# Grouped attention: key sums by 64 columns of ones, a 256-wide inverse, normalisation and output moved, V blocks regrouped

**Profile.** One profiled execution on the slowest core, in us unless ns is written; L12 is line 12 of the kernel. 1 busy time (PEld: TensorE's weight loads), 2 busy tenths in 40 slices (PEclk: granted clock), 3 DMA queues, 4 the chain that ended last, 5 costly groups with the idle time before them and its releaser, 6 DMA issues. The chain is left out here.

```text
span 5573.7 us, 95075 instructions
## 1 busy us (share of the span) xinstructions
PE 4920.9 (88%) x31384; PEld 3667.6 (66%) x31384; DVE 3625.5 (65%) x5212; ACT 3238.2 (58%) x4943; POOL 2589.8 (46%) x1723
## 2 busy tenths in 40 slices
PE   6999999999997799699899969767999999999987
PEld 5777676777766577455555559545777677667766
DVE  5777777777774344567666646235777777777764
ACT  5676767676662455355555620336677676767662
POOL 3666666676661233111111132003666676666661
PEclk9999999999998899699999979887999999999998
DMA  1000000000000000222222200101000000000000
GB/s 51 7 1 8 7 1 7 7 1 7 1 1 16 25 0 0 44 41 41 41 45 38 28 32 0 74 30 35 7 1 7 7 1 7 7 7 1 1 1 30
DMA packets 35067, 93.58 MB, mean 17 GB/s; under 512 B 12896, under 2 KB 22368, under 8 KB 33504
## 3 DMA queue, kind: packets, MB, share of 16 engines
q1 hardware_dynamic: 34656, 88.47, 7.2%
HBM read 55.80 MB, written 2.10 MB: 10 GB/s over the span
## 5 line engine op out<-in xcount | busy, mean ns | idle before, releaser
L1028 ACT ACTIVATE L_attn_probs<-L_attn_ps_s,L_attn_bias_now 128x512 f32<-128x512 f32 x1664 | 1093.8, 688 | 312.0 <-PE L_attn_ps_s L776 284.7
L739 POOL TENSOR_TENSOR L_attn_sums<-L_attn_sums,L_attn_probs 128x1024 f32<-128x1024 f32 x512 | 1224.7, 2392 | 103.8 <-POOL L_attn_sums L739 80.7
L930 DVE TENSOR_TENSOR L_attn_ps_x<-L_attn_probs,L_attn_ps_x 128x512 f32<-128x512 f32 x1408 | 978.0, 695 | 259.8 <-ACT L_attn_probs L1028 209.8
L942 DVE TENSOR_TENSOR L_attn_probs<-L_attn_probs,L_attn_ps_x 128x3072 f32<-128x3072 f32 (+2 forms) x384 | 933.7, 2460 | 85.9 <-PE L_attn_ps_x L825 85.9
L1034 ACT ACTIVATE L_attn_probs<-L_attn_probs 128x3072 f32<-128x3072 f32 (+2 forms) x384 | 774.7, 2051 | 122.9 <-DVE L_attn_probs L942 121.2
L774 PE MATMUL L_attn_ps_s<-L_attn_g_hi,L_attn_ctx_hi 128*128 128x512 f32 x1664 | 730.9, 439 | 125.6 <-ACT L_attn_probs L1028 93.0
L812 PE MATMUL L_attn_ps_u<-L_attn_probs,L_attn_v_sb 128*64 128x256 f32 (+1 forms) x6656 | 776.9, 384 | 0.0
L1564 ACT ACTIVATE L_cross_probsT<-L_cross_ps_st 128x512 f32<-128x512 f32 (+1 forms) x832 | 491.3, 597 | 367.9 <-PE L_cross_ps_st L1308 338.6
L775 PE MATMUL L_attn_ps_s<-L_attn_g_lo,L_attn_ctx_hi 128*128 128x512 f32 x1664 | 668.6, 402 | 0.0
L776 PE MATMUL L_attn_ps_s<-L_attn_g_hi,L_attn_ctx_lo 128*128 128x512 f32 x1664 | 667.0, 401 | 0.0
L1446 DVE TENSOR_REDUCE L_cross_part<-L_cross_ps_s 128x1 f32<-128x804 f32 x512 | 498.2, 992 | 242.5 <-PE L_cross_ps_s L1295 236.5
(11 more groups left out here) (288 smaller groups left out, 9218.4 us busy)
## 6 DMA issues: line engine op xcount, KB each, us to landing
L_cross_kx<-A SPq DMA_DIRECT2D x256, 100.5 KB, 2.8
L_attn_ctx_in<-in_ctxT SPq DMA_DIRECT2D x16, 804.0 KB, 4.4
memory_ctx<-in_ctx SPq DMA_DIRECT2D x8, 832.0 KB, 6.0
Bw<-in_ctxT SPq DMA_DIRECT2D x8, 804.0 KB, 4.4
memory_ctxT<-in_ctxT SPq DMA_DIRECT2D x8, 804.0 KB, 4.4
A<-in_L_mlp_w SPq DMA_DIRECT2D x4, 1024.0 KB, 6.0
X<-in_x SPq DMA_DIRECT2D x1, 2048.0 KB, 8.5
L_norm_wq<-in_L_w_wq SPq DMA_DIRECT2D x2, 1024.0 KB, 7.6
```

The costliest lines, as they stand in the source:

```text
L739: pool.tensor_tensor(both, both, p[:, k:k + 2, :], ALU.add).then_inc(added_up, 1)
L930: dve.tensor_tensor(high[:, :] if k == KT - 1 else ps_x[:, :], tile, ps_x[:, :], ALU.max).then_inc(maxed, 1)
L942: dve.tensor_tensor(s, s, ps_x[:, :].unsqueeze(1).to_broadcast([P, count, W]), ALU.subtract).then_inc(shifted, 1)
L1028: act.activation(probs[j % 2][:, k, :], ps_s[(KT * j + k) % 4][:, :], ACT.Identity, bias=bias_now[:, k:k + 1]).then_inc(taken, 1)
```

**Starting point.**

| What | Value |
|---|---|
| Time, median of 3 runs | 5564.36 us (5559.66 to 5569.71) |
| Profiled execution, its own time | 5575.49 us |
| Its span | 5573.7 us |
| Mean granted TensorE clock | 0.947 |
| TensorE busy | 4920.9 us (88%) |
| VectorE busy | 3625.5 us (65%) |
| ScalarE busy | 3238.2 us (58%) |
| GpSimd busy | 2589.8 us (46%) |

**Reference program.**

```python
qn = layernorm(x, ln_q_g, ln_q_b)
q = qn @ Wq * scale
kv = media @ Wkv
k, v = jnp.split(kv, 2, axis=-1)
q, k, v = (split_heads(q), split_heads(k), split_heads(v))
sim = jnp.einsum('bhid,bhjd->bhij', q, k)
neg_inf = jnp.finfo(sim.dtype).min
sim = jnp.where(media_mask[:, None, None, :], sim, neg_inf)
attn = jax.nn.softmax(sim, axis=-1)
out = jnp.einsum('bhij,bhjd->bhid', attn, v)
out = out.transpose(0, 2, 1, 3).reshape(x.shape[0], x.shape[1], INNER)
attn_out = out @ Wo
x = x + jnp.tanh(attn_gate) * attn_out
```

**Patch.** The key sums are taken with 64 columns of ones as the stationary operand, so each comes out already spread over the 64 partitions of its head; the reciprocal is taken of the whole 128 x 256 tile, straight from PSUM. The separate spreading by TensorE and the copy by ScalarE are gone. The normalisation follows the reciprocal at the end of a slot, and the output matmuls stand behind score tile 4 of the next. No slot makes more than three V blocks behind its scores: the one that stood ahead of the first value matmuls is dropped there, slots 1, 2, 4 and 6 make one behind score tile 8, and ScalarE copies the third block of a slot in the scoring loop of the next, behind tile 2.

```diff
@@ -604,10 +604,10 @@
     PV_RUNS = [range(0, 3), range(3, KT)]
     assert HG == 2 and NJ == 8 and V_PARTS == 7 and (NJ * KT) % 4 == 0
 
-    FILLS_IN_LOOP = {0: {2: (0, 0), 5: (0, 1), 8: (0, 2)}}
-    FILLS_BEHIND = [[(0, 3), (0, 4), (0, 5), (0, 6)]] + [[(1 + j // 2, f) for f in ((3, 4, 5, 6) if j % 2 else (0, 1, 2))]
-                                                        for j in range(NJ - 2)] + [[]]
-    FILL_ORDER = [f for j in range(NJ) for f in list(FILLS_IN_LOOP.get(j, {}).values()) + FILLS_BEHIND[j]]
+    FILLS_IN_LOOP = [{2: (0, 0), 5: (0, 1), 8: (0, 2)}, {8: (0, 6)}, {8: (1, 3)}, {}, {8: (2, 3)}, {}, {8: (3, 3)}, {}]
+    FILLS_BEHIND = [[(0, 3), (0, 4), (0, 5)]] + [[(1 + j // 2, f) for f in ((4, 5, 6) if j % 2 else (0, 1, 2))]
+                                                 for j in range(NJ - 2)] + [[]]
+    FILL_ORDER = [f for j in range(NJ) for f in list(FILLS_IN_LOOP[j].values()) + FILLS_BEHIND[j]]
     assert FILL_ORDER == [(i, f) for i in range(NJ // 2) for f in range(V_PARTS)]
 
     with Phase(nc, name) as ph:
@@ -618,7 +618,7 @@
         pads = ph.sb("pads", [P, KT])
         bias = ph.sb("bias", [P, B * KT])
         bias_now = ph.sb("bias_now", [P, KT])
-        ones = ph.sb("ones", [P, 2])
+        ones = ph.sb("ones", [P, width])
         ident_r = ph.sb("ident_r", [P, P], F32R)
         x_hi = ph.sb("x_hi", [P, 2, Q], F32R)
         x_lo = ph.sb("x_lo", [P, 2, Q], F32R)
@@ -633,7 +633,6 @@
         tops = ph.sb("tops", [P, 4], F32R)
         sums = [ph.sb(f"sums{i}", [P, 2, W]) for i in range(2)]
         v_sb = [ph.sb(f"v_sb{i}", [P, KT, 2 * P]) for i in range(2)]
-        inv = ph.sb("inv", [P, 4])
         inv_rows = ph.sb("inv_rows", [P, Q])
         u_sb = ph.sb("u_sb", [P, Q])
         ps_s = [ph.ps(f"ps_s{i}", [P, BANK]) for i in range(4)]
@@ -670,8 +669,6 @@
         pv_done = ph.sem("pv_done")
         sums_made = ph.sem("sums_made")
         inverted = ph.sem("inverted")
-        inv_spread = ph.sem("inv_spread")
-        inv_copied = ph.sem("inv_copied")
         u_ready = ph.sem("u_ready")
         out_made = ph.sem("out_made")
         x_added = ph.sem("x_added")
@@ -828,18 +825,10 @@
 
             def take_sums(J, j):
                 pe.wait_ge(added_up, ADDS * (J + 1))
-                for t in range(4):
-                    ins = pe.matmul(ps_m[:, 2 * t:2 * t + 2], sums[j % 2][:, 0, t * P:(t + 1) * P], ones[:, :], start=True, stop=True)
+                for i in range(HG):
+                    ins = pe.matmul(ps_m[i * width:(i + 1) * width, 0:Q], ones[:, :], sums[j % 2][:, 0, i * Q:(i + 1) * Q],
+                                    start=True, stop=True)
                 ins.then_inc(sums_made, 1)
-
-            def spread_inverse(J):
-                pe.wait_ge(inverted, J + 1)
-                for qt in range(2):
-                    for i in range(HG):
-                        ins = pe.matmul(ps_m[i * width:(i + 1) * width, qt * P:(qt + 1) * P],
-                                        inv[:, 2 * i + qt:2 * i + qt + 1].to_broadcast([P, width]), st.ident[:, :],
-                                        start=True, stop=True)
-                ins.then_inc(inv_spread, 1)
 
             def output(J, j):
                 pe.wait_ge(u_ready, J + 1)
@@ -853,6 +842,7 @@
                 started = not (first and j == 0)
                 finishing = not (first and j < 2)
                 ending = last and j == NJ - 1
+                fills_in_loop = FILLS_IN_LOOP[j]
                 pe.wait_ge(g_ready, J + 1)
                 if j == 0:
                     pe.wait_ge(ctx_ready, b + 1)
@@ -860,15 +850,11 @@
                     if k % 2 == 0 and (started or k > 2):
                         pe.wait_ge(taken, KT * J + (k - 2 if k < KT - 1 else k - 3))
                     scores(j, k)
-                    if k == 6 and finishing:
-                        spread_inverse(J - 2)
-                    if k == 10 and finishing:
+                    if k == 4 and finishing:
                         output(J - 2, (j - 2) % NJ)
-                    if k in FILLS_IN_LOOP.get(j, {}):
-                        make_v(b, FILLS_IN_LOOP[j][k])
+                    if k in fills_in_loop:
+                        make_v(b, fills_in_loop[k])
                 fills = list(FILLS_BEHIND[j])
-                if fills:
-                    make_v(b, fills.pop(0))
                 if started:
                     pe.wait_ge(exped, NG * J)
                     pe.wait_ge(v_taken, FILLS * b + V_PARTS * ((j - 1) // 2 + 1))
@@ -907,14 +893,12 @@
             drive(pe, slot)
 
             J = J_ALL
-            spread_inverse(J - 2)
             output(J - 2, NJ - 2)
             pe.wait_ge(exped, NG * J)
             for run in range(2):
                 pv(NJ - 1, run)
             pe.wait_ge(x_added, J - 1)
             take_sums(J - 1, NJ - 1)
-            spread_inverse(J - 1)
             output(J - 1, NJ - 1)
 
         @block.vector
@@ -954,10 +938,10 @@
 
             def invert(J):
                 dve.wait_ge(sums_made, J + 1)
-                dve.reciprocal(inv[:, :], ps_m[:, 0:8].rearrange("p (t c) -> p t c", c=2)[:, :, 0]).then_inc(inverted, 1)
+                dve.reciprocal(inv_rows[:, :], ps_m[:, 0:Q]).then_inc(inverted, 1)
 
             def normalise(J):
-                dve.wait_ge(inv_copied, J + 1)
+                dve.wait_ge(inverted, J + 1)
                 dve.tensor_tensor(u_sb[:, :], ps_u[:, 0:Q], inv_rows[:, :], ALU.mult).then_inc(u_ready, 1)
 
             def add(J, b):
@@ -978,8 +962,6 @@
                 ending = last and j == NJ - 1
                 for k in range(KT):
                     running_max(J, j, k)
-                    if finishing and k == 8:
-                        normalise(J - 2)
                 if finishing:
                     add(J - 2, b if j >= 2 else b - 1)
                 highest(J)
@@ -993,6 +975,7 @@
                 shift(J, j, 2)
                 if started:
                     invert(J - 1)
+                    normalise(J - 1)
                 if j == 1 and finishing:
                     take_statistics(J - 2, b - 1)
 
@@ -1050,14 +1032,11 @@
                 act.wait_ge(ctx_loaded, 16 * b + 16)
                 act.activation(ctx_hi[:, 0:S_EVEN], ctx_in[:, :], ACT.Copy).then_inc(ctx_hi_ready, 1)
 
-            def copy_inverse(J):
-                act.wait_ge(inv_spread, J + 1)
-                act.activation(inv_rows[:, :], ps_m[:, 0:Q], ACT.Copy).then_inc(inv_copied, 1)
-
             def slot(b, j, first, last):
                 J = NJ * b + j
                 finishing = not (first and j < 2)
                 ending = last and j == NJ - 1
+                fills_in_loop = FILLS_IN_LOOP[j]
                 if finishing:
                     act.wait_ge(added_up, ADDS * (J - 1))
                     act.sem_inc(act_passed, 1)
@@ -1066,31 +1045,24 @@
                     act.sem_inc(act_passed, 1)
                 for k in range(KT):
                     take_scores(b, J, j, k)
-                    if k == 6 and finishing:
-                        copy_inverse(J - 2)
-                    if k in FILLS_IN_LOOP.get(j, {}):
-                        take_v(b, FILLS_IN_LOOP[j][k])
+                    if k == 2 and j > 0 and FILLS_BEHIND[j - 1]:
+                        take_v(b, FILLS_BEHIND[j - 1][2])
+                    if k in fills_in_loop:
+                        take_v(b, fills_in_loop[k])
                 if j == NJ - 1 and not last:
                     context_high(b + 1)
-                fills = list(FILLS_BEHIND[j])
-                for _ in range(2):
-                    if fills:
-                        take_v(b, fills.pop(0))
+                if FILLS_BEHIND[j]:
+                    take_v(b, FILLS_BEHIND[j][0])
                 if not ending:
                     g_high(J + 1)
-                if fills:
-                    take_v(b, fills.pop(0))
-                exponential(J, j, 0)
-                if fills:
-                    take_v(b, fills.pop(0))
-                exponential(J, j, 1)
-                exponential(J, j, 2)
+                if FILLS_BEHIND[j]:
+                    take_v(b, FILLS_BEHIND[j][1])
+                for n in range(NG):
+                    exponential(J, j, n)
 
             context_high(0)
             g_high(0)
             drive(act, slot)
-            copy_inverse(J_ALL - 2)
-            copy_inverse(J_ALL - 1)
 
 def narrow_attention_phase(nc, st, io, name, heads, width):
 
```

**Outcome.** The kernel now needs 4.1% less time.

The changed kernel takes 5336.82 us (median of 4 runs, 5331.3 to 5340.46) against 5567.03 us for the kernel before: a ratio of 0.9587, 95% interval 0.957 to 0.9603, so 230 us or 4.1% less. The profiled execution has a span of 5335.6 us beside 5573.7 us.

The account below looks back on a forecast made before the run. No single engine was taken to bound a slot, but a chain through TensorE, ScalarE and VectorE. Terms 130 + 25 - 20 + 77 - 10 gave about 202 us saved, so 5362 us, range 5310 to 5450.

Parts of the forecast that it names:

- the slot is a chain through all engines: Grouped attention stages, 128 slots of 24 to 25 us: no single engine bounds a slot, though TensorE is busiest.
- The loop gives back 1.0 us a slot: Scoring loop: VectorE's stretch from first to last maximum, 11.15 us, shrinks by some 1.0 us per slot, 130 us in all.
- the charge for the V copy that enters the loop: Scoring loop: about 0.5 us for the V copy, set against thirteen maxima at 0.74 us, 9.6 us.
- The stall between the exponentials: Four slots of eight: ScalarE waits 1.00 us for a V block and copies it 0.38 us; moving it saves 77 us.
- 0.4 us for the block ahead of the value matmuls: Ahead of the first value matmuls: dropping the V block frees about 0.4 us in half the slots, 25 us.
- 0.3 us back for the second copy: Scoring loops of four slots in eight: the second V copy takes about 0.3 us back, 20 us.
- The loop's two terms together: Scoring loop: the 130 us given back, less the 20 us for the second V copy.
- The wide reciprocal just fits: Before the first maximum: reciprocal estimated at 1.75 us, 2.2 us with the normalise, fits VectorE's 2.28 us idle time.
- The 10 us taken off: Before the first maximum: 10 us deducted from the gain for overflow of the reciprocal and normalise.
- The way to a slower kernel that was named: Reciprocal from PSUM over 4 us delays every slot's first maximum by 2 us: near 5600 us; chance of slower 0.05.
- The 64-column sums cost TensorE no more: Key sums on TensorE: the 64-column sums cost no more than the old ones.
- A faster kernel was the right side: Whole kernel: chance of faster 0.93, same 0.02, slower 0.05.

**Why the prediction was right, and where it was off.**

The forecast was 5362 us, from a sum of 202 us; measured were 5336.8 us and 230 us. A slot is one batch and two heads, j = 0 to 7; 128 slots in the two stages.

**The main cause.** The change takes two separate waits out of the slots. The larger is in the scoring loop: with the V blocks put back where they had been, so that only the sums, the inverse and their place were new, the kernel took 5386.7 us, 181 us less than before. The smaller is between the exponentials, where ScalarE stood for a V block in half the slots: the V blocks moved alone took the kernel to 5463.7 us, 104 us less. They share about 50 us. Within the loop, most is the *place* of the normalise and the output, not the matmuls that are gone. Before, the output matmuls and the wait ahead of them stood behind score tile 10, near the end of the loop, and left a gap of 1.43 us in VectorE's maxima; behind tile 4 a gap of 0.27 us is left in slots 3, 5 and 7. With the new sums and V blocks but normalise and output left late, the gap was 1.43 us again, TensorE's wait ahead of the output was 1.24 us in slots 3, 5 and 7 where it had been 0.58 us, and the kernel took 5427.3 us, 90 us more than with the whole change.

**That the slot is a chain through all engines and no engine's busy time sets it**: right. VectorE worked 233 us more and the kernel was 230 us faster.

**The loop gives back 1.0 us a slot, 130 us, with VectorE as its limit**: right in its mechanism, too small. From the first maximum to the end of the last, slots 3, 5 and 7 went from 11.13 to 9.68 us, 1.45 us less, with 0.27 us of gaps left. The term was mis-sized by the charge for the V copy that enters the loop: 0.5 us was put down for it, and with the V blocks put back, without that copy, the same stretch took 9.68 us as well, so it cost nothing there. TensorE's wait for VectorE's last maximum rose too, from 5.3 to 41.4 us in all, but it was 29.1 us with the V blocks alone and 7.8 us with the sums and places alone, so it rose mostly with the V blocks and is no sign of the shorter loop.

**The stall between the exponentials, in which ScalarE waits for a V block and copies it, 1.2 us in 64 slots, 77 us**: right. With the V blocks moved alone, slots 4 and 6 went from 25.2 to 23.8 us, and slots 3 and 5, which had no stall, from 23.9 to 23.5 us: 1.4 against 0.4 us. With all but the V blocks changed, the stall was there again and slots 4 and 6 were 1.2 us longer than 3 and 5.

**0.4 us for the block ahead of the value matmuls, 25 us**: right in size where it applied. With the V blocks moved alone slot 3 went from 23.94 to 23.53 us; slot 1, where a second block enters the loop, gained only 0.06 us.

**0.3 us back for the second copy, 20 us**: too small with the new sums. It made the maxima 0.27 us longer in slot 6 while the old sums stood, and with the new ones 0.67 us in slots 4 and 6, 0.39 us in slot 1 and 0.24 us in slot 2, about 32 us in all. The loop's two terms together, 130 - 20 = 110 us, compare with 1.16 us in 128 slots, 148 us.

**The wide reciprocal just fits, at 1.75 us estimated**: right in the outcome. It took 1.756 us; the forecast's own rows, 180 ns and 6 ns for each further column, give 1.69 us and not 1.75 us. The 2.28 us of room were read in one slot; it was 3.31 us in slots 3, 5 and 7 and 1.68 us in slot 2. In slots 3, 5 and 7 0.24 us were left, and the first maximum waits for ScalarE, which comes out of the exponentials at that time. In slots 2, 4 and 6 nothing was left. The 10 us taken off, for a reciprocal that runs over the idle time, were not needed even so: with the reciprocal replaced by a 0.43 us copy, which leaves the sums uninverted, the two attention stages took 2914.1 us against 2913.7 us, so a slightly sooner first maximum brought nothing. The way to a slower kernel that was named, a reciprocal of over 4 us, did not come about. The Trainium skill, "VectorE: DVE Perf Modes", section "First, the fixed hardware budget", says that the reciprocal is an iterative divide with a repeat count of 8. The trace agrees that it is dear per column: (1756 - 180) / 252 = 6.3 ns a column, while a copy of the same 256 columns took 423 ns in all.

**The 64-column sums cost TensorE no more**: right. Their matmuls took 84 us in all, and the old ones 130 us.

**What was missed**: slot 7, the last of a batch, in which VectorE also prepares the next context. Its maxima became 1.45 us shorter like those of slots 3 and 5, but it gained 0.25 us (26.17 to 25.92 us). In it, VectorE lost 1.08 us to a collision with GpSimd that was not there before; the rows stand in the last section.

A faster kernel was the right side, and the miss has parts that partly cancel. The loop gave 148 us against 110 us, the 10 us for a reciprocal that runs over were not needed, and the collision took about 15 us that nobody had put down: 148 + 77 + 25 - 15 = 235 us, an estimate from these sizes, against 236.7 us measured in the two stages.

**What to carry to other kernels.**

An operation that is ten times as dear (0.18 to 1.76 us) can be free where its engine waits anyhow; read the idle time just ahead of the next operation in the order of time, not the engine's total. When work is taken off an engine that then waits for another, look at the wait: with the place unchanged, 85 us of matmuls went and 64 us of them came back as waiting. Dropping them brought 36 us in the stages, and making the consumer's input some 7 us sooner and moving the consumer forward in the loop brought 96 us more. A stop of one engine near the end of a pipelined loop has few steps left to be absorbed in: 1.43 us behind tile 10 became 0.27 us behind tile 4. Gains of two parts do not add where each removes slack that the other used: here 181 and 104 us made 231.

**What the hardware showed that was not expected.**

A copy of 13 columns by VectorE took 1.25 us in the kernel after and 0.17 us before. The timeline of VectorE and GpSimd in slot 7 of the kernel after:

```profile
976.22 1.82 DVE L934 TENSOR_TENSOR L_attn_ctx_lo<-L_attn_ctx_in,L_attn_ctx_hi 128x1608 fp32r<-128x1608 f32 x1
976.50 2.67 POOL L742 TENSOR_TENSOR L_attn_sums<-L_attn_sums,L_attn_probs 128x512 f32<-128x512 f32 x1 [0.18 <-POOL L_attn_sums L739]
...
977.96 1.25 DVE L937 COPY L_attn_bias_now<-L_attn_bias 128x13 f32 x1
979.13 3.34 DVE L926 TENSOR_TENSOR L_attn_probs<-L_attn_probs,L_attn_ps_x 128x3072 f32<-128x3072 f32 x1
```

and the same instructions in the kernel before:

```profile
848.47 1.28 POOL L745 TENSOR_TENSOR L_attn_sums<-L_attn_sums,L_attn_probs 128x512 f32<-128x512 f32 x1 [0.18 <-POOL L_attn_sums L742]
850.91 1.82 DVE L950 TENSOR_TENSOR L_attn_ctx_lo<-L_attn_ctx_in,L_attn_ctx_hi 128x1608 fp32r<-128x1608 f32 x1
852.65 0.17 DVE L953 COPY L_attn_bias_now<-L_attn_bias 128x13 f32 x1
```

GpSimd's last addition, 1.28 us elsewhere, started 0.28 us after VectorE's subtraction and took 2.67 us: counted back from its end (979.17), 1.28 us of work began at 977.89, when the subtraction was nearly over. The small copy then started at 977.96 and ended with GpSimd's addition. By these times each stood for the other in turn. Before, the slot was longer and GpSimd's last addition had ended 1.16 us ahead of the subtraction. The Trainium skill, "SBUF — State Buffer", section "SBUF: two separate sides", states that VectorE and GpSimd share a port pair as an exclusive lock: where a VectorE operation in a two-port mode meets a GpSimd operation, or one with two SBUF inputs meets a GpSimd operation that reads SBUF, the one that starts first holds the ports for the whole instruction and the other waits. The rows agree with it for the addition behind the subtraction, which has two SBUF inputs. The small copy has one; that it was held as well would fit a two-port mode, which the profile does not show.

The collision depends on where GpSimd stands. With the V blocks alone the small copy took 0.17 us. With the V blocks put back and the rest changed, it took 0.57 us and the subtraction 2.02 instead of 1.82 us, 0.60 us lost in 12 of these 14 slots, and slot 7 gained 0.84 us. With the whole change 1.08 us were lost, and slot 7 gained 0.25 us. In both, the maxima of slot 7 had become 1.45 us shorter, so the slot lost about what the collision took: some 15 us in the 14 slots that load the next context. That is not the cost to the whole kernel: with the reciprocal replaced by a copy the collision was the same, slot 7 came out 0.65 us shorter and slot 0 0.58 us longer, and no run here took the collision alone away.
